# A two-layer image kernel: attention's products split over two engines, a later subtraction in the spectral filter, and normalisations moved into the inverse transform

### What does this kernel compute?

```python
# layer 0: attention of 8 heads x 8 dims inside each pixel, and a feed-forward net
x_norm = layernorm(x_nhwc, g1, b1)
Q, K, V = x_norm @ Wq, x_norm @ Wk, x_norm @ Wv            # 8 heads of 8
scores = einsum("bnhwd,bmhwd->bnmhw", Q, K) / hd ** 0.5     # head against head, per pixel
a = einsum("bnmhw,bmhwd->bnhwd", softmax(scores, axis=2), V)
y = relu(x_norm + a @ W_O)
y = relu(y @ ffn1_w.T + ffn1_b) @ ffn2_w.T + ffn2_b
x = relu(layernorm(y, g2, b2) + x)
# layer 1: a filter in the frequency domain, then convolutions
F = rfft2(layernorm(x)); mag, phase = abs(F) + 1e-8, arctan2(F.imag, F.real)
local = hardswish(dwconv3(conv1x1(concat(mag, phase))))
filters = conv1x1(local * sigmoid(conv1x1(mean(local))))    # 9 taps per channel and point
fm = sum(patches3x3(mag) * softmax(mag_filters, axis=taps))
fp = sum(patches3x3(phase) * softmax(phase_filters, axis=taps))
x = x + irfft2(fm * cos(fp) + 1j * fm * sin(fp))
y = hardswish(dwconv3(conv1x1(layernorm(x), ffn1_w)))
y = conv1x1(y * hardsigmoid(se2 @ relu(se1 @ mean(y))), ffn2_w)
return x + y
```

### Which lines change?

Attention: GpSimd makes the query-key products of two of the four rows of a chunk, from a copy of Q that ScalarE makes; the residual is added by VectorE after the output projection, where TensorE had accumulated it by a product with the identity; ScalarE's exponential comes before the square and the normalisation. Filter: the nine taps lie in PSUM without gaps (four, four and one per bank); the subtraction of the maximum is issued one step later, and all behind it lags by one step more; the exponentials lie in pairs of neighbouring points. Last stage: centring, variance and scaling of the first three chunks are issued inside the inverse transform's second half, in banks 6 and 7. Output: SyncE issues the stores, alternating with the next image's loads; the first load group is one pair of chunks and not two.

```diff
@@ attention
-        XFIRST = 2
+        XFIRST = 1
+        QK_POOL = 2
+        QK_DVE = RPC - QK_POOL
...
-                pe.matmul(bank(BANK_SUM), WO[:, :], OS, start=True, stop=False)
-                pe.matmul(bank(BANK_SUM), IDN, XN[(u - 3) % 4], start=False, stop=True).then_inc(s_attn_projected, 1)
+                pe.matmul(bank(BANK_SUM), WO[:, :], OS, start=True, stop=True).then_inc(s_attn_projected, 1)
...
+            if qk:                                   # ScalarE
+                c = k - 1
+                act.wait_ge(s_q_made, im * NCH + c + 1)
+                if later(c):
+                    act.wait_ge(s_qk_pool, im * (NCH * QK_POOL) + QK_POOL * c)
+                act.activation(QS, bank(BANK_Q, QK_POOL * W, QK_DVE * W), ACT.Copy).then_inc(s_q_copied, 1)
+            if sm:                                   # moved up, from behind rstd of nt
+                act.wait_ge(s_scores_shifted, im * NCH + k - 1)
+                act.activation(bank(BANK_SC), bank(BANK_SC), ACT.Exp, scale=HD ** -0.5).then_inc(s_score_exp, 1)
...
-                act.wait_ge(s_attn_projected, im * NCH + k - 2)
+                act.wait_ge(s_attn_residual, im * NCH + k - 2)
                 act.activation(Y0, bank(BANK_SUM), ACT.Relu).then_inc(s_attn_relu, 1)
...
-                shape = [P, 2 * RPC, NH, NH, HD]
+                shape = [P, 2 * QK_DVE, NH, NH, HD]
                 dve.tensor_tensor(pr, q.unsqueeze(3).broadcast_to(shape),
                                   kf.unsqueeze(2).broadcast_to(shape), ALU.mult).then_inc(s_qk_products, 1)
+            if at:
+                c = k - 3
+                dve.wait_ge(s_attn_projected, im * NCH + c + 1)
+                dve.tensor_tensor(bank(BANK_SUM), bank(BANK_SUM), XN[(u - 3) % 4], ALU.add).then_inc(s_attn_residual, 1)
...
+            if live[1]:                              # GpSimd, ahead of its products with V
+                c = k - 1
+                pool.wait_ge(s_q_copied, im * NCH + c + 1)
+                pool.wait_ge(s_kv_copied, im * (NCH * 2) + 2 * (c + 1))
+                if later(c):
+                    pool.wait_ge(s_scores, im * NCH + c)
...
+                for r in range(QK_POOL):
+                    pool.tensor_tensor(pr[:, QK_DVE + r], qs[:, r].unsqueeze(3).broadcast_to(shape),
+                                       kf[:, QK_DVE + r].unsqueeze(2).broadcast_to(shape), ALU.mult).then_inc(s_qk_pool, 1)
@@ filter
+            if prev := at(b, u, 2, full):            # TensorE: after the next logits, ahead of the tap sums
+                q, n = prev
+                pe.wait_ge(s_filt_max, im * NF + n + 1)
+                for j, (_, n_taps) in enumerate(BANKED):
+                    mx = MXF[q % 2].unsqueeze(1).broadcast_to([P, n_taps, P])
+                    i = pe.matmul(bank(3 * (q % 2) + j, n_taps * P), NEGI[:, :], mx, start=False, stop=True,
+                                  skip_group_check=True)
+                i.then_inc(s_filt_shifted, 1)
...
-            if now:                                  # was last in the step
-                pe.wait_ge(s_filt_max, im * NF + n + 1)
...
-                dve.tensor_reduce(DEN[q], EE[q % 2].rearrange("p (n t) -> p n t", t=T9), X, ALU.add).then_inc(s_filt_sum, 1)
+                dve.tensor_reduce(DEN[q].rearrange("p (y i) -> p y i", i=2),
+                                  EE[q % 2].rearrange("p (y t i) -> p y i t", t=T9, i=2), X, ALU.add).then_inc(s_filt_sum, 1)
...
-                act.activation(EE[q % 2].rearrange("p (n b t) -> p b t n", b=3, t=3), logits(q),
-                               ACT.Exp).then_inc(s_filt_exp, 1)
+                act.activation(EE[q % 2].rearrange("p (y t i) -> p t y i", t=T9, i=2),
+                               logits(q).rearrange("p (t y i) -> p t y i", t=T9, i=2), ACT.Exp).then_inc(s_filt_exp, 1)
...
-                e = EE[q % 2].rearrange("p (y i j) -> p i j y", i=3, j=3)
-                d = PD[q].rearrange("p (i j y) -> p i j y", i=3, j=3)
+                e = EE[q % 2].rearrange("p (y i j b) -> p i j y b", i=3, j=3, b=2)
+                d = PD[q].rearrange("p (i j y b) -> p i j y b", i=3, j=3, b=2)
@@ inverse transform and last stage
+                for stage, ready in ((centre4, CENTRED_AT), (variance4, VARIANCE_AT)):
+                    if k in ready:
+                        stage(pe, im, ready.index(k))
+        CENTRED_AT, VARIANCE_AT, SCALED_AT = (3, 8, 13), (4, 9, 14), (7, 12, 15)
...
+                if k in SCALED_AT:
+                    n = SCALED_AT.index(k)
+                    scale4(dve, im, n, n, 0)
...
+        NEARLY = 3
...
-                norm = not isinstance(k, int) or k < NCH
+                norm = not isinstance(k, int) or NEARLY <= k < NCH
@@ output
-            for j in range(NCH // 2):                # ScalarE
-                act.wait_ge(s_out_ready, im * NCH + 2 * j + 2)
...
+            store(0)                                 # SyncE
+            for j in range(1, NCH // 2):
+                store(j)
+                if more:
+                    refill(j - 1)
             if more:
-                for j in range(NCH // 2):
-                    sp.wait_ge(s_written[j], (im + 1) * 32)
-                    x_load(sp, im + 1, j, 0 if j < XFIRST else 1)
+                refill(NCH // 2 - 1)
```

More of the change, by code:

```diff
@@ L111, in build @@
         PROD = part(RPC * 2 * 512)
+        QS = part(2 * W)
         PV = [part(RPC * 2 * 512) for _ in range(2)]
@@ L193, in build @@
         s_attn_projected = sem("s_attn_projected")
+        s_attn_residual = sem("s_attn_residual")
+        s_q_copied = sem("s_q_copied")
+        s_qk_pool = sem("s_qk_pool")
         s_ln1 = sem("s_ln1")
@@ L335, in a_pe @@
                     pe.wait_ge(s_qk_products, im * NCH + c)
+                    pe.wait_ge(s_q_copied, im * NCH + c)
                 for r in range(RPC):
@@ L479, in a_dve @@
         def a_dve(dve, im, k, u, live):
-            nx, qk, sm, _, _, rs, nt = live
+            nx, qk, sm, at, _, rs, nt = live
             sc = lay3(bank(BANK_SC), NH)
@@ L484, in a_dve @@
                 dve.wait_ge(s_qk_products, im * NCH + c + 1)
+                dve.wait_ge(s_qk_pool, im * (NCH * QK_POOL) + QK_POOL * (c + 1))
                 if later(c):
@@ L532, in a_dve @@
                     dve.wait_ge(s_scores, im * NCH + c)
-                q = bank(BANK_Q).rearrange("p (g n d) -> p g n d", g=2 * RPC, n=NH)
-                kf = KV[(u - 1) % 4][:, 0:RPC * W].rearrange("p (g m d) -> p g m d", g=2 * RPC, m=NH)
-                pr = PROD.rearrange("p (g n m d) -> p g n m d", g=2 * RPC, n=NH, m=NH)
-                shape = [P, 2 * RPC, NH, NH, HD]
+                q = bank(BANK_Q, QK_DVE * W).rearrange("p (g n d) -> p g n d", g=2 * QK_DVE, n=NH)
+                kf = KV[(u - 1) % 4][:, 0:QK_DVE * W].rearrange("p (g m d) -> p g m d", g=2 * QK_DVE, m=NH)
+                pr = PROD[:, 0:QK_DVE * 2 * 512].rearrange("p (g n m d) -> p g n m d", g=2 * QK_DVE, n=NH, m=NH)
+                shape = [P, 2 * QK_DVE, NH, NH, HD]
                 dve.tensor_tensor(pr, q.unsqueeze(3).broadcast_to(shape),
                                   kf.unsqueeze(2).broadcast_to(shape), ALU.mult).then_inc(s_qk_products, 1)
+            if at:
+                c = k - 3
+                dve.wait_ge(s_attn_projected, im * NCH + c + 1)
+                dve.tensor_tensor(bank(BANK_SUM), bank(BANK_SUM), XN[(u - 3) % 4], ALU.add).then_inc(s_attn_residual, 1)
         def a_pool(pool, im, k, u, live):
+            if live[1]:
[4 more added lines that the diff above has]
+                    pool.wait_ge(s_scores, im * NCH + c)
+                kf = KV[(u - 1) % 4][:, 0:RPC * W].rearrange("p (r s m d) -> p r s m d", r=RPC, s=2, m=NH)
+                qs = QS.rearrange("p (r s n d) -> p r s n d", r=QK_POOL, s=2, n=NH)
+                pr = PROD.rearrange("p (r s n m d) -> p r s n m d", r=RPC, s=2, n=NH, m=NH)
+                shape = [P, 2, NH, NH, HD]
+                for r in range(QK_POOL):
+                    pool.tensor_tensor(pr[:, QK_DVE + r], qs[:, r].unsqueeze(3).broadcast_to(shape),
+                                       kf[:, QK_DVE + r].unsqueeze(2).broadcast_to(shape), ALU.mult).then_inc(s_qk_pool, 1)
             if live[2]:
@@ L866, in logits @@
         def logits(q):
-            return PS[:, 3 * (q % 2):3 * (q % 2) + 3, 0:3 * P].rearrange("p b (t n) -> p b t n", t=3)
+            return PS[:, 3 * (q % 2):3 * (q % 2) + 3, :].rearrange("p b n -> p (b n)")[:, 0:T9 * P]
+        BANKED = [(t0, min(4, T9 - t0)) for t0 in range(0, T9, 4)]
         head_in = LOC.rearrange("p (q k y) -> p k q y", q=NQ, y=QY)
@@ L878, in d_pe @@
                 for t in range(T9):
-                    i = pe.matmul(bank(b0 + t // 3, P, (t % 3) * P), HWG[:, t * P:(t + 1) * P], LOCP[q],
-                                  start=(t % 3 == 0), stop=(t % 3 == 2), skip_group_check=True)
+                    i = pe.matmul(bank(b0 + t // 4, P, (t % 4) * P), HWG[:, t * P:(t + 1) * P], LOCP[q],
```

(83 more changed lines are left out.)

10 lines of the change are left out of this document (1 added, 9 removed).

### Where does the old version spend its time?

One profiled execution on the slowest core, in us unless ns is written; L12 is line 12 of the kernel. 1 busy time (PEld: TensorE's weight loads), 2 busy tenths in 40 slices (PEclk: granted clock), 3 DMA queues, 4 the chain that ended last, 5 costly groups with the idle time before them and its releaser, 6 DMA issues.

```text
span 28528.0 us, 401309 instructions
## 1 busy us (share of the span) xinstructions
PE 23256.8 (82%) x127364; PEld 17398.2 (61%) x127364; DVE 19791.7 (69%) x22029; ACT 17912.2 (63%) x27073; POOL 14215.7 (50%) x6609
## 2 busy tenths in 40 slices
PE   7888878878788887888878878788887887878888
PEld 5566665666656666566665666656666566665666
DVE  7666676666766667666676666766667666676666
ACT  6566665666656666566665666656666566665666
POOL 4455544455444554445544455444554445544455
PEclk9899998999989899898998999999899899999999
DMA  0101101011010110101101011010110101101011
GB/s 20 35 24 35 23 23 35 24 35 23 23 35 24 35 23 23 35 24 35 23 23 35 24 35 23 23 35 24 35 24 22 35 24 35 26 19 35 25 34 29
DMA packets 952914, 796.00 MB, mean 28 GB/s; under 512 B 70450, under 2 KB 861138, under 8 KB 951604
## 3 DMA queue, kind: packets, MB, share of 16 engines
q1 hardware_dynamic: 910708, 645.79, 10.6%
q10 hardware_dynamic: 40960, 134.25, 1.5%
HBM read 138.57 MB, written 134.22 MB: 10 GB/s over the span
## 4 chain that ended last, share of the span: by engine, by line
PE 47%; DVE 26%; ACT 11%; issue 5%; DMA 4%; SPq 3%; POOL 2%; ACTq 1%; DVEq 1%; POOLq 0%
DVE parts L908 10%; PE ps L879 8%; PE ps L897 6%; DMA arena<-arena 4%; DVE ps L487 3%; PE ps L1080 3%; DVE arena L537 3%; SPq L1290 2%; PE ps L331 2%; PE ps L362 2%; PE ps L591 2%; PE ps L993 2%; PE ps L995 2%; PE ps L1004 2%; PE ps L353 1%
## 5 line engine op out<-in xcount | busy, mean ns | idle before, releaser
L956 POOL TENSOR_TENSOR arena<-arena 128x1152 f32<-128x1152 f32 x2080 | 6798.3, 3274 | 729.0 <-ACT arena L944 657.8
L551 POOL TENSOR_TENSOR arena<-arena 128x1024 f32<-128x1024 f32 x2048 | 3972.8, 1974 | 5406.3 <-DVE arena L520 3697.4
L944 ACT ACTIVATE arena<-ps 128x1152 f32<-128x1152 f32 x2080 | 4800.8, 2308 | 1073.0 <-PE ps L897 1073.0
L1263 POOL TENSOR_TENSOR parts<-arena,vectors 64x520 fp32r<-64x520 f32 x2048 | 2919.6, 1426 | 4092.3 <-ACT parts L1141 4013.0
L908 DVE TENSOR_REDUCE parts<-ps 128x128 fp32r<-128x1152 f32 x2080 | 2824.1, 1358 | 1057.8 <-PE ps L879 1053.8
L915 DVE TENSOR_REDUCE arena<-arena 128x128 f32<-128x1152 f32 x2080 | 2813.7, 1353 | 303.3 <-ACT arena L944 269.2
L1080 PE MATMUL ps<-parts,w_conv 128*128 128x512 f32 x9216 | 2754.0, 444 | 10.4 <-DVE parts L1208 10.4
L879 PE MATMUL ps<-parts 128*128 128x128 f32 x18720 | 2503.5, 281 | 294.2 <-ACT parts L929 294.2
L879 PEld LDWEIGHTS ps<-parts 128*128 128x128 f32 x18720 | 2502.0, 201 | 370.1 <-ACT parts L929 296.9
L888 PE MATMUL ps<-tables,arena 128*128 128x128 f32 x18720 | 2473.8, 278 | 113.3 <-POOL arena L956 113.3
L897 PE MATMUL ps<-parts,neg_identity 128*128 128x384 f32 x6240 | 1716.8, 385 | 948.3 <-DVE parts L908 948.3
(11 more groups left out here) (171 smaller groups left out, 47811.8 us busy)
## 6 DMA issues: line engine op xcount, KB each, us to landing
arena<-arena SPq DMA_DIRECT2D x2048, 128.0 KB, 2.5
x_chan<-x_dram SPq DMA_DIRECT2D x512, 256.0 KB, 5.6
out_dram<-x_chan ACTq DMA_DIRECT2D x512, 256.0 KB, 5.5
arena<-arena SPq DMA_DIRECT2D x384, 152.0 KB
arena<-arena SPq DMA_DIRECT2D x128, 384.0 KB, 8.6
arena<-arena SPq DMA_DIRECT2D x384, 108.0 KB, 2.7
arena<-arena SPq DMA_DIRECT2D x64, 512.0 KB, 5.2
arena<-arena SPq DMA_DIRECT2D x64, 480.0 KB, 7.3
```

What stands on the lines that cost most here:

```text
L551: pool.tensor_tensor(pv[:, r], pb[:, r].unsqueeze(4).broadcast_to(shape), v[:, r].unsqueeze(2).broadcast_to(shape), ALU.mult).then_inc(s_p ...
L944: act.activation(EE[q % 2].rearrange("p (n b t) -> p b t n", b=3, t=3), logits(q), ACT.Exp).then_inc(s_filt_exp, 1)
L956: pool.tensor_tensor(d, e, win, ALU.mult).then_inc(s_filt_products, 1)
L1263: pool.tensor_tensor(lay3(XW2[mu % 2], XPW)[part_], x_rows, vec_of("unit")[part_].unsqueeze(2).broadcast_to([C, 4, XPW]), ALU.mult).then_i ...
```

### What were the times without the change?

| | |
|---|---|
| median time | 28533.01 us |
| profiled execution: its time, its span | 28529.79 us, 28528.0 us |
| busy: TensorE, VectorE, ScalarE, GpSimd | 82%, 69%, 63%, 50% of the span |
| mean granted TensorE clock | 0.914 of full speed |
| one image: from the forward transform's first product to the next image's (338.13 us, 1229.19 us) | 891.06 us |

### What was expected?

The prediction took VectorE to bound attention and GpSimd's product to fill the filter's step. Savings of 16, 8, 16 and 2 us add to 42 us per image, 1340 us in all: about 27,150 us, range 26,600 to 27,900.

### Did it help?

The kernel now needs 3.5% less time.

The changed kernel takes 27511.1 us (median of 4 runs, 27507.57 to 27521.34), against 28526.8 us for the kernel before on the same chip: a ratio of 0.9645, 95% interval 0.9628 to 0.9662. That is 1016 us, or 31.8 us for each of the 32 images. In the profiled execution (span 27508.1 us) the granted TensorE clock is 0.924 of full speed on average (0.914 before).

What follows compares the result with a forecast made beforehand.

Steps and rivals of the forecast that it cites:

- 23 less 5 us in the last stage: Last stage: three normalisations run alone for 23 us before the first convolution; moved, they cost TensorE about 5 us.
- Attention, forecast 16 us: Attention: a step falls to 13.7 us, about 1 us saved in 16 steps, 16 us per image.
- bound by VectorE: one step takes 14.71 us: Attention: VectorE sets the pace, 14.71 us from one query-key product to the next, 4.42 us of it that product.
- VectorE's floor: Attention: VectorE loses 2.21 us and gains a residual addition of about 0.70 us, so its floor is 13.2 us.
- ScalarE's 12.6 us per step: Attention: ScalarE, some 12.6 us busy per step, gets a copy of Q and stands close behind VectorE.
- Filter, forecast 8 us: Filter: 0.2 us saved in 65 steps, less one more step of filling and an allowance for the sum: 8 us.
- deferring the subtraction takes the TensorE-VectorE round trip off the loop: Filter: issuing the subtraction later removes the round trip between TensorE and VectorE from the loop; filter saving 8 us.
- VectorE's 2.99 us: Filter: VectorE's three operations, 2.99 us, then bind the step, provided the sum over pairs keeps its 1.35 us.
- Last stage, forecast 16 us: Last stage: the first three normalisations move inside the inverse transform, 16 us saved per image.
- they cost TensorE about 5 us: Last stage: the three normalisations, placed inside the inverse transform, cost TensorE about 5 us; 16 us saved.
- Output and reload, forecast 2 us: Image's end: SyncE's stores free ScalarE, but reloads wait behind stores; 2 us saved per image.
- the fear that reloads behind stores would hold the third attention step: Image's end: reloads wait behind stores and the third attention step for all loads; in the slower case, 10 us per image.

### Why was the prediction right or wrong?

The main cause of the measured outcome is not one part: of 31.8 us per image, the last stage's earlier normalisations give 10.3 us (undone alone, the kernel takes 27840.21 instead of 27511.1 us), SyncE's stores with the smaller first load group 7.1 us (27738.37 us), and attention 9.6 us by the two traces. With the residual's product put back on TensorE the kernel takes 27677.76 us, 5.2 us more per image, and in that trace the second image's attention gives back 3.1 of the 9.6 us; the other 6.5 us stay with the split of the query-key products and the moved exponential, which no run parts. The filter's 65 steps gave about 4 us. The forecast was 42 us per image and 27,150 us. Its range held the time, but no term had its size, and errors in both directions partly cancelled: that the total came near was in part luck. The sum was also not carried through exactly: 32 times 42 us from 28,533 us is 27,190 us, and 23 less 5 us in the last stage is 18 us, not 16.

*Attention, forecast 16 us, measured 9.6 us.* The step that failed is "bound by VectorE: one step takes 14.71 us", taken for all 16 steps. That was VectorE's pace in the first of them, while it worked off a backlog, behind a TensorE that already needed more. Once they meet, a step takes 15.38 us, TensorE is busy for 14.84 us of it, and the rest is its one wait for ScalarE. Giving half of a 4.42 us product to GpSimd took 1.53 us off VectorE, net of the addition it gained, and the full step only went to 14.89 us. With the residual put back on TensorE and the split kept, it is 15.38 us again; what attention still gains there lies mostly in the first steps, where VectorE does set the pace (109.39 us from the first K and V products to the eighth sum of scores, 114.03 us before). The shortening of the full step comes from the 0.86 us product that left TensorE, less new waiting for the residual. The split is what makes that possible. With the residual on VectorE and no split, the steps take 16.6 us and more, and the kernel 28696.3 us, above the kernel before. VectorE's 4.42 us product then lies in a ring with TensorE's whole step. VectorE's floor was forecast well (13.2 us; 13.10 us busy), but ScalarE's 12.6 us per step was too much: it is busy for 11.76 us of a full step before and 11.92 us after, with the copy of Q. GpSimd's two new products took 2.36 us each and not 1.97 us, and still fit.

*Filter, forecast 8 us, measured 3.9 us.* Right were the durations: GpSimd's product at 2732 ns (forecast 2.2 to 2.9 us), ScalarE's exponential at 1252 ns (2308 ns before), the sum unchanged. The step that failed is "deferring the subtraction takes the TensorE-VectorE round trip off the loop" and leaves VectorE's 2.99 us to bind. It did take that round trip off, and put another in its place: TensorE issues the subtraction behind logits that wait for the previous exponential, so exponential, logits and subtraction follow one another: 1.26 + 1.22 + 0.59 us and hand-overs, 3.27 us, where 3.28 us was the ring before. Two runs show it: with the old order and the new layout the old ring is back (3.33 us, 27742.79 us in all, 7.2 us per image slower), and with the new order and the old layout a step is 4.37 us and more (30122.85 us). Each half of the filter's change alone gives back more than the 3.9 us that both gain.

GpSimd's gain fits a rule, though not in full. The Trainium skill (GPSIMD Engine Reference, section 7, Performance pitfalls for Q7 kernels) puts reads whose step is over 8 bytes at about 2.9 cycles per element instead of 1.9; an estimate by it has the product fall by a third. The traces agree with the direction: 2.84 ns per element at 36 bytes, 2.37 ns in pairs, 1.93 ns in attention's product. With the layout alone undone the product took 3249 ns, against 2732 ns.

ScalarE's exponential fits another one. The Trainium skill (SBUF — State Buffer, the note on cachelines in Door 1: The DMA port swizzle) says that SBUF is served in lines of 16 bytes and wants at least two accesses in each for full bandwidth. The traces agree for a write: 2258 ns with one element per line, when the layout alone is undone, and 1252 ns with two neighbours.

*Last stage, forecast 16 us, measured 10.3 us.* The mechanism was right: three normalisations moved into the inverse transform's second half bring the first convolution forward. The term "they cost TensorE about 5 us", with nothing left behind the transform, was mis-sized. The second half of the transform got about 7 us longer (14.57 us before; 1566.31 to about 1587.9 us after), and 6.8 us remain between its end and the first convolution, since the second chunk is scaled three quarters through the loop, its rows still have to move, and the third chunk's normalisation waits behind them.

*Output and reload, forecast 2 us, measured 6.4 us by the traces and 7.1 us by the run.* The step that failed is the fear that reloads behind stores would hold the third attention step, which waits for all loads. SyncE alternates in about 3.4 us per pair and has issued its last load at about 1775 us; the third chunk is centred at 1783.38 us without a wait. The first steps of attention are no longer than before (13.53 and 13.07 us; 13.56 and 13.67 us). What ScalarE saved was forecast too small: with 16 stores to issue it reached the next image's first square 7.1 us after that image was centred. Of these, 1.2 us are the last issues, and 5.69 us follow its branch at the end of the loop over images, which the change lets it pass while TensorE still projects.

### What carries over to other kernels?

Read the step of a software pipeline late in its steady part, on two engines, and look for a ring through several engines before trusting the largest busy time: here VectorE was relieved in attention, GpSimd and ScalarE in the filter, and each time TensorE's program order, or the ring through it, set the full step. Moving an instruction later in an in-order engine opens one ring and closes another, so write down the new ring with its durations. And the plainest gains stood between the stages, where engines wait: work moved into a neighbouring stage, and DMA issues taken off an engine that the next stage needs first. Look at what stands behind such issues, too: here it was more than the issues themselves.

### What did the runs show of the hardware that was not expected?

The same 1152 exponentials cost ScalarE 2308 ns when written 36 bytes apart and 1252 ns when written in adjacent pairs, while VectorE's sum over them was indifferent to reading at a step of 8 bytes instead of 4 (1345 and 1353 ns). GpSimd's product of 1024 elements took 1976 ns with the values and 2360 ns with the keys, for which no run gives the reason.

ScalarE's branch at the end of the loop over images was followed by 5.69 us without an operation or a shown wait when it came behind 16 store issues (5.44 us in the kernel before). It cost nothing where it fell under TensorE's output projection. No run gives its reason.

Where a ring left TensorE idle for longer in each step, the granted clock was lower in some of the steps. With all four rows of the query-key product on VectorE, TensorE stood idle for 2.53 us of a full step, and the clock was 1.00 in one step (16.60 us) and 0.91 in the next (18.28 us); in three full steps of the changed kernel, with 0.83 to 0.86 us idle, it was 1.00. In the filter with the later subtraction and the old layout, the clock was 0.50, the lower level of 1.2 GHz, in a stretch of 4.5 us in which TensorE was busy for 2.09 us, and the nine logits took 2.15 us there and 1.22 us in later steps. What made the clock fall in one step and not in the next, no run shows.
